# Clears of a DRAM accumulator paced by the groups of the first stage, the last quarter issued behind it

### Which function is being tuned?

```python
h = jnp.maximum(_layernorm(x, axis=-1), 0.0)
mean = jnp.mean(h, axis=0)
var = jnp.var(h, axis=0)
h = (h - mean) * jax.lax.rsqrt(var + EPS) * gamma + beta
feat_in = h @ W_in + b_in
feat_out = h @ W_out + b_out
a_in = jax.ops.segment_sum(feat_in[src] * iw[:, None], dst, num_segments=N)
a_out = jax.ops.segment_sum(feat_out[dst] * ow[:, None], src, num_segments=N)
xi = jnp.concatenate((a_in, a_out), axis=1) @ W_x2i + b_x2i
hh = h @ W_h2h
i_i, i_n = jnp.split(xi, 2, axis=1)
h_i, h_n = jnp.split(hh, 2, axis=1)
input_gate = jax.nn.sigmoid(i_i + h_i)
new_gate = jnp.tanh(i_n + h_n)
out = x + new_gate + input_gate * (h - new_gate)
```

### What was edited?

Three clears are in flight instead of two. The loop of the clears has 23 rounds of three; clear k of round i now also waits until `h_ready` has passed group 4i + k, so that three clears follow each four groups of x. The last 24 clears and the three of the rest are issued after the gathers of the first four tiles, and the gathers of tiles four and five stand behind them. The number of clears and what they write stay as they are.

```diff
--- before.py
+++ after.py
@@ -76,7 +76,7 @@
     PRE_ROWS = PRE_PER_P * P
     CLEARS = 4 * BODIES
     CLEAR = PRE_PER_P // CLEARS
-    CLEARS_AHEAD = 2
+    CLEARS_AHEAD = 3
     REST_CLEARS = [(r, min(CLEAR, PRE_PER_P - r)) for r in range(CLEARS * CLEAR, PRE_PER_P, CLEAR)]
     assert CLEARS % CLEARS_AHEAD == 0
 
@@ -414,13 +414,14 @@
             pool.dma_start(bx_row[:], b_x2i.rearrange("(o n) -> o n", o=1)).then_inc(weights_in, 16)
 
 
-            with pool.Fori(1, CLEARS // CLEARS_AHEAD) as i:
+            def clear(i, k):
+                pool.wait_ge(pre_cleared[k], i * 16)
+                pool.dma_start(pre_by_p[:, bass.ds((i * CLEARS_AHEAD + k) * (CLEAR * H2), CLEAR * H2)],
+                               zeros).then_inc(pre_cleared[k], 16)
+            with pool.Fori(1, BODIES) as i:
                 for k in range(CLEARS_AHEAD):
-                    pool.wait_ge(pre_cleared[k], i * 16)
-                    pool.dma_start(pre_by_p[:, bass.ds((i * CLEARS_AHEAD + k) * (CLEAR * H2), CLEAR * H2)],
-                                   zeros).then_inc(pre_cleared[k], 16)
-            for k, (r, n) in enumerate(REST_CLEARS):
-                pool.dma_start(pre_by_p[:, r * H2:(r + n) * H2], zeros[:, 0:n * H2]).then_inc(rest_cleared, 16)
+                    pool.wait_ge(h_ready, i * SLOTS + k)
+                    clear(i, k)
 
 
             GATHERS_AHEAD = SLOTS + 2
@@ -454,7 +455,14 @@
                         in_=pre_new[d][b][:, :], in_offset=None, compute_op=ALU.add).then_inc(scattered, 16)
 
             pool.wait_ge(edge_tables, 1)
-            for t in range(GATHERS_AHEAD):
+            for t in range(SLOTS):
+                gather(t, t % SLOTS)
+            with pool.Fori(BODIES, CLEARS // CLEARS_AHEAD) as i:
+                for k in range(CLEARS_AHEAD):
+                    clear(i, k)
+            for k, (r, n) in enumerate(REST_CLEARS):
+                pool.dma_start(pre_by_p[:, r * H2:(r + n) * H2], zeros[:, 0:n * H2]).then_inc(rest_cleared, 16)
+            for t in range(SLOTS, GATHERS_AHEAD):
                 gather(t, t % SLOTS)
 
             def tile(t, turn, b):
```

### What does the profiler show before the change?

How to read it: one execution, slowest core, us unless ns; L and a number is a source line. 1 busy time by engine, 2 the same in 40 slices (tenths; PEclk the granted TensorE clock), 3 DMA queues, 4 the chain that set the end, 5 groups by cost and what they waited for, 6 DMA issues and landing times.

```text
span 2768.1 us, 42577 instructions
## 1 busy us (share of the span) xinstructions
PE 2184.6 (79%) x9847; PEld 1630.8 (59%) x9847; DVE 1968.6 (71%) x7118; ACT 1449.2 (52%) x2862; POOL 1895.0 (68%) x1692
## 2 busy tenths in 40 slices
PE   3555557877777877877778787778779999999998
PEld 2444444555555555555555555555558888888886
DVE  4888877655655665655655655656469999999998
ACT  2666664444444444444444444444446666666665
POOL 3111122667777776676676667766679999999999
PEclk8555558999999999999999999999989999999999
DMA  8999993666666666666666666666568777777776
GB/s 338 398 394 390 400 360 73 97 98 100 97 98 100 98 99 101 97 97 101 96 98 100 97 99 99 97 100 98 87 203 280 283 283 276 276 280 283 280 275 232
DMA packets 147606, 516.09 MB, mean 186 GB/s; under 512 B 20844, under 2 KB 21624, under 8 KB 122616
## 3 DMA queue, kind: packets, MB, share of 16 engines
q0 software_dynamic: 90336, 259.32, 45.4%
q1 hardware_dynamic: 57240, 256.43, 25.9%
HBM read 258.68 MB, written 256.98 MB: 186 GB/s over the span
## 4 chain that ended last, share of the span: by engine, by line
DMA 36%; POOL 27%; issue 25%; DVE 5%; ACT 3%; PE 2%; POOLq 1%; SPq 1%; ACTq 0%; DVEq 0%
DMA pre_gates<-pres,rows_u 28%; POOL hs L475 9%; POOL hs L470 8%; DMA xs<-in_x 7%; POOL pre_gates L452 6%; POOL pres L435 2%; ACT hs L506 2%; DVE ln_stats L699 2%; POOL g L481 1%; DMA pres<-in_x,gidx 1%; DVE ln_mv L707 1%; DMA edge_rows<-in_edge_weight_n 0%; ACT pres L544 0%; PE psum L926 0%; SPq L338 0%
## 5 line engine op out<-in xcount | busy, mean ns | idle before, releaser
L452 POOL DMA_INDIRECT pre_gates<-pres,rows_u x392 | 663.5, 1693 | 265.3 <-DMA pre_gates<-pres,rows_u 153.8
L435 POOL DMA_INDIRECT pres<-in_x,gidx x392 | 393.4, 1004 | 232.3 <-POOL gidx L430 153.1
L506 ACT ACTIVATE hs<-xs,ln_b,ln_r 128x256 f32<-128x256 f32 (+1 forms) x782 | 416.2, 592 | 75.3 <-DMA xs<-in_x 75.2
L827 DVE CAST rows_u<-rows_f 128x1 uint32<-128x1 f32 x196 | 30.2, 154 | 550.0 <-DMA pre_gates<-pres,rows_u 550.0
L555 ACT ACTIVATE e_std<-e_mv,eps_col 128x2 f32<-128x2 f32 x196 | 57.9, 295 | 678.8 <-DVE e_mv L788 678.8
L972 PE MATMUL psum<-M_hi,gT_hi 128*128 128x512 f32 x784 | 357.7, 456 | 4.9 <-DVE s L762 4.9
L950 PE MATMUL psum<-ident,cols 128*128 128x128 f32 x392 | 80.3, 287 | 333.6 <-DVE cols L721 321.9
L940 PE MATMUL psum<-ident,hs 128*128 128x128 f32 (+1 forms) x782 | 191.1, 425 | 180.4 <-ACT hs L506 180.3
L973 PE MATMUL psum<-M_lo,gT_hi 128*128 128x512 f32 x784 | 330.4, 421 | 0.0
L974 PE MATMUL psum<-M_hi,gT_lo 128*128 128x512 f32 x784 | 325.3, 415 | 0.0
L972 PE MATMUL psum<-Wh_hi,gT_hi 128*128 128x512 f32 (+1 forms) x782 | 310.8, 398 | 0.0
(11 more groups left out here) (141 smaller groups left out, 5465.0 us busy)
## 6 DMA issues: line engine op xcount, KB each, us to landing
pre_gates<-pres POOLq DMA_DIRECT2D x98, 1024.0 KB, 7.6
xs<-in_x SPq DMA_DIRECT2D x194, 512.0 KB, 5.2
pres<-pre_gates SPq DMA_DIRECT2D x97, 1024.0 KB, 6.9
out<-g SPq DMA_DIRECT2D x97, 512.0 KB, 4.8
pres<-in_x,gidx POOLq DMA_INDIRECT x392, 2.9
pre_gates<-pres,rows_u POOLq DMA_INDIRECT x392, 5.0
Wx<-in_L_gnn_W_x2i POOLq DMA_DIRECT2D x2, 512.0 KB, 8.4
xs<-in_x SPq DMA_DIRECT2D x2, 336.0 KB, 5.7
```

What stands on the lines that cost most here:

```text
L435: nc.gpsimd.indirect_dma_start(out=xg[d][b], out_offset=None, in_=x, in_offset=bass.IndirectOffsetOnAxis(ap=gidx[:, b, d:d + 1], axis=0)). ...
L452: nc.gpsimd.indirect_dma_start(out=pre, out_offset=bass.IndirectOffsetOnAxis(ap=rows_u[d][b][:, 0:1], axis=0), in_=pre_new[d][b][:, :], in ...
L506: ins = nc.scalar.activation(hs[0:n_p, b, j, :], xs[0:n_p, b, j, :], ACT.Relu, bias=ln_b[0:n_p, bass.ds(group, 1), j], scale=ln_r[0:n_p, b ...
```

### How fast was the old version?

| what | value |
|---|---|
| median of three runs | 2774.46 us |
| profiled execution, its own time | 2770.01 us |
| span of the profile | 2768.1 us |
| TensorE busy | 2184.6 us (79%) |
| VectorE busy | 1968.6 us (71%) |
| ScalarE busy | 1449.2 us (52%) |
| GpSimd busy | 1895.0 us (68%) |
| read from and written to DRAM | 258.68 and 256.98 MB |
| chain that ended last: the scatters' DMA | 28% of the span |
| chain that ended last: DMA of the loads of x | 7% |

### What did the forecast say?

It took the first stage to be bound by DMA: 366 - 3 + 11 + 64 = 438 us for the clears, first scatter near 441 instead of 458, 17 us less, later stages unchanged; 2757 us, 8 in 10 between 2743 and 2771.

### Did it help?

Slower: a run takes 0.7% more time than it did.

The changed kernel takes 2789.59 us, the median of five runs (2787.36 to 2793.88), against 2771.11 us for the kernel before on the same chip (2766.23 to 2775.49): ratio 1.007, 95% interval 1.0052 to 1.0089. It is slower by 18.5 us. The profiled executions have spans of 2768.1 and 2789.7 us.

The account below looks back on a forecast made before the run.

Parts of the forecast that it names:

- What bounds the first stage: First stage: bound by DMA at a share of 1.01 and 392 GB/s; after the change 3.4 us a group.
- the 3.3 us limit: First stage after the change: a group carries 1.31 MB, which takes 3.3 us at 392 GB/s.
- The start: Before 47 us: some eight clears issued there before now wait, about 20 us of transfer time lost.
- The tail: Behind the loop: 24 full clears and 2.25 in the rest, 64 us, after eight gather issues, about 11 us.
- the forecast 441: First scatter, waiting for the clears: near 441 us instead of 458, 17 us less.
- The forecast's 366 us: End of the first stage's loop: 93 more groups from near 47 us end at about 366 us, 47 us earlier.
- The other side: First-stage loop no quicker than 3.6 us a group, first scatter near 465 us, kernel about 2782 us; chance of slower 0.07.

### Why was the prediction wrong?

The prediction was 2757 us, faster by half a per cent; the kernel took 2789.59 us against 2771.11, slower by 0.7%.

**The main cause.** The 24 clears put behind the first stage lie on the path of the first scatter, and the stage did not end early enough to pay for them. The first scatter came 78.8 us behind the start of the column statistics' aggregation instead of 41.1, a loss of 37.7 us, while the aggregation itself started only 13.8 us earlier (403.20 against 417.00 us). 37.7 less 13.8 is the 23.9 us by which the first scatter was late, and 18.5 us were left in the medians. Two runs show both halves. With nine clears moved out of the tail into the idle stretch near 30 us, the kernel took 2778.2 us against 2776.03 for the one before (ratio 0.9992 to 1.0011): no loss was left. With eight buffers of x in the first stage instead of four and the clears untouched, it took 2745.96 us against 2776.03, because the aggregation then started at 350.17 us and the same tail was more than paid for.

**What bounds the first stage: this step failed.** The prediction took the stage to be bound by bytes, because the DMA share was 1.01, and gave it 3.4 us a group once a quarter of the clears had left. Both kernels issued 80 loads of x from 60 to 360 us, 3.75 us a group, with 119 and 106 MB moved. The stage is a closed loop of four buffers: a group holds its buffer for at least 7.2 us after it has landed, VectorE wants a group each 3.05 us, and so a load may take some 5.0 us to land; the median was 6.7 us before and 6.3 us after. The relu that frees a buffer comes behind the statistics of the next group, so each late load holds the buffer ahead of it for longer too, 8.2 us on average before and 8.6 us after. The whole turn was 15.1 and 14.9 us, and a quarter of it is the pace.

Two clears for four groups gave 4.6 us to landing and 3.33 us a group, four gave 7.6 and 3.95, three free ones in flight 8.6 and 4.48 (67 loads in 300 us). The run with two for four moved only 316 GB/s, and VectorE still waited for x, so bytes alone did not bound it. The run with four for four had a DMA share of 1.00 at 397 GB/s and does not tell the two limits apart, and neither does the kernel before by itself. Eight buffers with three clears for four groups let each load take 15.3 us and still ran at 3.15 us a group and 416 GB/s, which is the 3.3 us limit that had been worked out, at a somewhat higher rate. In the kernel before, each clear waited only for an earlier clear, so the clears filled what the loads left free. Its full DMA share said that the engines had work, and not that fewer bytes would make the stage shorter.

The Trainium skill, "Perfetto Trace Analysis", section "Optimization Strategy", says that the same gap repeated on the engine that should be saturated can mean too few buffers. The traces agree: VectorE's wait for x came 35 times in 300 us, 49.2 us in all, and fell to 4.2 us in 270 us with eight buffers.

The Trainium skill, "DMA: Bandwidth & Descriptors", section "Specifications", gives about 358 GB/s as the HBM limit of a core, a stack's 716 GB/s halved between two cores. By it a group of 1.31 MB would take 3.66 us, an estimate close to the 3.75 us found, and would have looked like the explanation. The traces don't show this limit where one core is busy: the kernel before moved 396 GB/s from 60 to 360 us, and with eight buffers the same clears and loads ran at 419 GB/s from 180 to 240 us.

**Clears and loads at the same moment: in part open.** Three clears for four groups made the loads land hardly faster than 3.7 for four had done (a median of 6.3 against 6.7 us). The pacing issues each clear at the `h_ready` that also releases a load. The loads became uneven: by place in the round of four they took 5.5, 7.3, 6.7 and 5.1 us, where before all lay between 6.6 and 7.0, and VectorE's waits became fewer and longer (35 instead of 52). That the pacing is what made them uneven was not tried by itself.

**The start: foreseen, and of the right size.** The prediction said that eight clears or so would no longer run before 47 us, worth about 20 us of transfer. The kernel before issued eleven clears by then and the changed one three. The changed kernel moved 15 GB/s from 30 to 40 us, and filling that stretch with nine clears took 16.8 us off the first scatter.

**The tail: the mechanism was right, its size too small.** The prediction had 64 us for the tail's clears and 11 us for the gathers ahead of them. From the loop's last clear to the tail's first were 13.6 us (390.73 to 404.31), and from there to the first scatter 77.6 us. Each clear cost 2.77 us in the end, by the runs with 15, 24 and 48 of them, and not 2.44. A clear alone did take 2.4 us in the tail too (452 to 467 us), but four loads of x for the third stage and four more gathers, which the sum left out, go through the same stretch. The 41 us between the forecast 441 and the measured 481.95 us are these: the loop's last clear came at 390.73 us where 363 had been forecast, 27.7 us late because the stage was slow; the gathers took 2.6 us more than 11; and from the tail's first clear to the first scatter it took 77.6 us where 64 and 3 had been meant, 10.6 us more. (The forecast's 366 us for the end of the stage is a small slip as well: 47 us and 93 groups of 3.4 us make 363.)

**The other side was named.** The strongest way to a slower kernel was given as a loop that stays at 3.6 us a group or more, with 2782 us. That is what happened, at 3.75, and the longer tail took the time to 2789.59. Its chance, 0.07, was far too low: before the change VectorE waited for x 50.0 us in 300 with 3.75 us a group, and no row showed that this wait would shrink with the bytes.

### What carries over to other kernels?

Before a transfer is taken out of a stage whose DMA share is 1, work out the turn of its buffers: time to land plus the time from landing to release, over the number of buffers. Take both as means over many loads and with their waits: from the medians and the one undelayed group here it would be (6.7 + 7.2)/4 = 3.5 us; the means, 6.7 and 8.2 us with 0.2 us to the next issue, give 3.8, near the 3.75 us that were measured. If that is above both the engine's own pace and the byte limit, more buffers shorten the stage, and fewer bytes help only as far as each load lands sooner. Work put behind a stage for an idle stretch is free only as far as it fits into that stretch (here 10 to 11 clears, against the 24 put there: an estimate from the first scatter's distance to the start of the aggregation, 41 to 42 us with no clears there, 53.9 with 15 and 78.8 with 24), and an idle stretch ahead of the stage can be filled as well, if the small loads that the stage waits for have landed first.

### What did the runs show of the hardware?

- The time from issue to landing of a 512 KB load depended on what stood beside it: 3.3 us alone, 4.6, 6.3 and 7.6 us with two, three and four paced clears for four groups, 6.7 us with two free clears in flight, 8.6 us with three, 15.3 us with three paced clears and up to eight loads.
- One core moved 416 GB/s over 270 us of mixed reads and writes, where 396 GB/s had looked like the limit at the same DMA share of 1.
- Clears issued freely ahead of small loads delayed these by about their own transfer time: the edge lists were used at 49.40 us with three free clears in flight (14 clears issued by then, 11 landed), at 30.45 us with two (6 issued, 4 landed), and at 27.12 us with three clears and then none. Eight more clears at 2.44 us are 19.5 us, and 49.40 less 30.45 is 19.0.
- GpSimd's additions and multiplications on 128x512 in the third stage took 1399 ns on average before, 1297 ns after the change and 1522 ns with eight buffers, the fastest kernel of the three. The third stage is the same code in all of them, and from the last scatter to the end they took 747.6, 750.2 and 748.7 us: the difference did not reach the time.
